# Work ahead of attention: one variant of the raw keys, heads on halves of the array, first attention's data first

## The edit

Of the raw keys TensorE makes only the first variant; the two halves of both layers have a bank each. VectorE swaps the pairs with a shuffle, rotates the 64 rotary rows and writes them once; ScalarE copies the latents out and copies both parts to the place of the other order. The RMS scaling is done on 64 rows, and adding its epsilon moves into ScalarE's square root. The absorbed products of the first layer use the two row halves of the array for even and odd heads, the value-output products its two column halves, without doubled value weights, with four banks and the evictions shared by ScalarE and VectorE. The loads of x and of the first layer's weights are issued ahead of the second layer's, and the first layer is computed first; the masks are built before the layer norm's last step. The scratch tiles are laid out anew. Long runs of removed lines are cut.

```diff
-            L["wkv"] = view(o, 768, "p (e c m) -> p e c m", e=3, c=DC); o += 768
+            L["wkv"] = view(o, 256, "p (c m) -> p c m", c=DC); o += 256
...
         def pe_key_raw(eng, L, K, src, half):
...
+            for c in range(DC):
+                t = eng.matmul(ps[:, K.banks[half], :], L["wkv"][:, c, :], src[:, c, half_of[half]],
+                               start=c == 0, stop=c == DC - 1)
             t.then_inc(K.raw, 1)
         def pe_key_ssq(eng, K, half):
             eng.wait_ge(K.sq, half + 1)
-            eng.matmul(ps[:, 4, :], ones[0:R, :], keytmp[0:R, 1, :], start=True, stop=True).then_inc(K.ssq, 1)
-        def pe_key_tokens(eng, L, K):
+            eng.matmul(ps[0:R, half, :], ones[0:R, 0:R], keytmp[0:R, half, :], start=True, stop=True).then_inc(K.ssq, 1)
+        def pe_key_tokens(eng, L, K, bank, latents):
+            eng.wait_ge(K.latent, latents)
             eng.wait_ge(K.rotated, 2)
             for b in range(NB):
-                t = eng.transpose(ps[:, 4, b * R:(b + 1) * R], L["key"][0:R, 0, b * P:(b + 1) * P], ident[0:R, 0:R])
+                t = eng.transpose(ps[:, bank, b * R:(b + 1) * R], L["key"][0:R, 0, b * P:(b + 1) * P], ident[0:R, 0:R])
             t.then_inc(K.tok_done, 1)
...
+        def dve_key_rope(eng, L, K, half):
+            ts, t4 = half_of[half], "p (b t) -> p b t"
+            raw, own, swapped = ps[R:P, K.banks[half], :], L["key"][R:P, 0, ts], keytmp[R:P, half, :]
+            eng.wait_ge(K.raw, half + 1)
+            eng.stream_shuffle(swapped, raw, swap_pairs).then_inc(K.parts, 1)
+            eng.tensor_tensor(own.rearrange(t4, b=4), raw.rearrange(t4, b=4),
+                              L["cos"][R:P, 0, :].unsqueeze(1).to_broadcast([R, 4, P]), ALU.mult).then_inc(K.parts, 1)
+            eng.wait_ge(K.parts, 2 * half + 1)
+            eng.tensor_tensor(swapped.rearrange(t4, b=4), swapped.rearrange(t4, b=4),
+                              L["sin"][R:P].unsqueeze(1).to_broadcast([R, 4, P]), ALU.mult).then_inc(K.turned, 1)
+            eng.wait_ge(K.parts, 2 * half + 2)
+            eng.wait_ge(K.turned, half + 1)
+            eng.tensor_tensor(own, own, swapped, ALU.add).then_inc(K.rotated, 1)
+        def dve_key_rms(eng, L, K, half):
+            eng.wait_ge(K.root, half + 1)
+            eng.reciprocal(keytmp[0:R, half, :], keytmp[0:R, half, :]).then_inc(K.inv, 1)
+            eng.wait_ge(K.inv, half + 1)
+            eng.scalar_tensor_tensor(L["key"][0:R, 0, half_of[half]], ps[0:R, K.banks[half], :], kv_norm[0:R, :],
+                                     keytmp[0:R, half, :], ALU.mult, ALU.mult).then_inc(K.latent, 1)
+        def act_key_latent(eng, L, K, half):
+            eng.wait_ge(K.raw, half + 1)
+            raw = ps[0:R, K.banks[half], :]
+            eng.activation(L["key"][0:R, 0, half_of[half]], raw, ACT.Copy).then_inc(K.latent, 1)
+            eng.activation(L["key"][R:P, 1, half_of[half]], raw, ACT.Copy).then_inc(K.latent, 1)
+        def act_key_square(eng, K, half):
+            eng.wait_ge(K.raw, half + 1)
+            eng.activation(keytmp[0:R, half, :], ps[0:R, K.banks[half], :], ACT.Square).then_inc(K.sq, 1)
+        def act_key_root(eng, K, half):
+            eng.wait_ge(K.ssq, half + 1)
+            eng.activation(keytmp[0:R, half, :], ps[0:R, half, :], ACT.Sqrt, bias=rms_eps[0:R, :],
+                           scale=1.0 / R).then_inc(K.root, 1)
+        def act_key_place(eng, L, K, half, latent=False):
+            ts = half_of[half]
+            eng.wait_ge(K.rotated, half + 1)
+            eng.activation(L["key"][0:R, 1, ts], L["key"][R:P, 0, ts], ACT.Copy).then_inc(K.placed, 1)
+            if latent:
+                eng.wait_ge(K.latent, half + 1)
+                eng.activation(L["key"][R:P, 1, ts], L["key"][0:R, 0, ts], ACT.Copy).then_inc(K.placed, 1)
+        def act_key_tokens(eng, L, K, bank):
             eng.wait_ge(K.tok_done, 1)
-            eng.activation(L["kvn"], ps[:, 4, :].rearrange("p (b r) -> p b r", b=NB), ACT.Copy).then_inc(K.tok, 1)
+            eng.activation(L["kvn"], ps[:, bank, :].rearrange("p (b r) -> p b r", b=NB), ACT.Copy).then_inc(K.tok, 1)
...
+        keysX, keysA = Keys("X", (5, 6)), Keys("A", (7, 4))
+        VO_BANK = (5, 6, 7, 4)
         normA = Norm("nA")
-        s_ch1 = sem("dve_chain1")
         LA, LX = layer["A"], layer["X"]
+        ABSX_BANK = (6, 2)
+        def vo_evacuate(eng, n):
+            name, m = ("A", n) if n < 4 else ("X", n - 4)
+            dst, src = layer[name]["wvo"][:, 2 * m:2 * m + 2, :], ps[:, VO_BANK[n % 4], :].rearrange("p (q f) -> p q f", q=2)
+            eng.wait_ge(vo_done, n + 1)
+            if n % 2:
+                eng.tensor_copy(dst, src).then_inc(vo_out["dve"], 1)
+            else:
+                eng.activation(dst, src, ACT.Copy).then_inc(vo_out["act"], 1)
...
                 load(eng, "krX", wkvcT[0:R, :], a["X_kvcT"])
-                load(eng, "krX", wkr2[0:R, :], a["X_kr2"])
+                load(eng, "krX", wkr[0:R, :], a["X_kr"])
+                load(eng, "kvX", LX["wkv"][:, :, 0:R], a["X_kvc"])
+                load(eng, "seg", small[:, 0:NB].bitcast(i32), a["seg"])
+                load(eng, "x", x, a["x"])
+                load(eng, "kvA", LA["wkv"], a["A_wkv"])
+                load(eng, "kvA", kv_norm, a["A_norm"])
+                load(eng, "ropeA", rope["A"][0], a["cosA"])
+                load(eng, "ropeA", rope["A"][1], a["sinA"])
+                load(eng, "absA", wqnT, a["A_qnT"])
+                load(eng, "absA", kbT, a["A_kbT"])
                 load(eng, "ctx", ctxT0, a["ctxT"])
-                load(eng, "kvX", LX["wkv"][:, 0, :, 0:R], a["X_kvc"])
-                load(eng, "kvX", LX["wkv"][:, 1, :, R:P], a["X_kvc"])
                 load(eng, "ropeX", rope["X"][0], a["cosX"])
                 load(eng, "ropeX", rope["X"][1], a["sinX"])
-                load(eng, "x", x, a["x"])
                 load(eng, "absX", wuqT, a["X_uqT"])
                 load(eng, "absX", wukT, a["X_ukT"])
...
+                load(eng, "voA", wvT["A"], a["A_vT"])
+                load(eng, "voA", wo["A"], a["A_o"])
                 load(eng, "voX", wvT["X"], a["X_vT"])
                 load(eng, "voX", wo["X"], a["X_o"])
-                load(eng, "voA", wvT["A"], a["A_vT"])
-                load(eng, "voA", wo["A"], a["A_o"])
                 load(eng, "qX", LX["wq"][0:QC, 0].rearrange("p (q e) m -> p q (e m)", e=2)[:, :, R:P + R], a["X_qr"])
                 load(eng, "qX", LX["wdq"], a["X_dq"])
                 for c in range(DC):
                     load(eng, "qA", LA["wq"][:, c].rearrange("p (q e) m -> p q (e m)", e=2)[:, :, R:P + R],
                          a["A_qr"][:, c])
-                load(eng, "seg", small[:, 0:NB].bitcast(i32), a["seg"])
                 load(eng, "gate", gate_w, a["E_gate"])
                 load(eng, "gate", gate_b, a["E_gate_b"])
...
             @block.vector
             def _(eng):
-                ch = Chain(eng, s_ch1)
                 eng.wait_ge(kr_done, 1)
...
+                eng.tensor_copy(LX["wkv"][:, :, R:P], ps[:, 0, 0:DC * R].rearrange("p (c m) -> p c m", c=DC)).then_inc(kr_ready, 1)
                 loaded(eng, "x")
-                normA.dve(eng)
-                loaded(eng, "kvA", "ropeA")
-                dve_keys(eng, ch, LA, keysA, True)
+                normA.dve_begin(eng, 0)
                 loaded(eng, "seg")
                 eng.wait_ge(s_const, 12)
                 eng.tensor_copy(small[:, 16:16 + NB], small[:, 0:NB].bitcast(i32)).then_inc(s_seg, 1)
@@ -426,104 +440,120 @@
                     eng.tensor_scalar(maskX[:, b, :], maskX[:, b, :], small[:, 16 + b:17 + b], None,
                                       ALU.subtract).then_inc(s_seg, 1)
                 flat = maskX.rearrange("p b t -> p (b t)")
-                late = view(rawA, 1024)
                 eng.wait_ge(s_seg, 1 + NB)
-                eng.wait_ge(absA_done, 4)
                 eng.tensor_scalar(late, flat, 0.0, NEG, ALU.is_gt, ALU.mult).then_inc(s_seg, 1)
                 eng.wait_ge(s_seg, 2 + NB)
                 eng.tensor_scalar(flat, flat, -8.0, NEG, ALU.is_lt, ALU.mult).then_inc(s_seg, 1)
                 eng.wait_ge(s_seg, 3 + NB)
                 eng.tensor_tensor(flat, flat, late, ALU.add).then_inc(s_seg, 1)
-                for n in range(H):
-                    L, p = (LX, n) if n < 8 else (LA, n - 8)
-                    eng.wait_ge(vo_done, n + 1)
-                    eng.tensor_copy(L["wvo"][R:P, p, :], ps[R:P, 2 + n % 2, D:2 * D]).then_inc(vo_odd, 1)
+                normA.dve_end(eng, 0)
+                loaded(eng, "kvA", "ropeA")
+                for half in range(2):
+                    dve_key_rope(eng, LA, keysA, half)
+                loaded(eng, "ropeX")
+                for half in range(2):
+                    dve_key_rope(eng, LX, keysX, half)
+                for half in range(2):
+                    dve_key_rms(eng, LA, keysA, half)
+                for n in range(1, H // 2, 2):
```

(204 more changed lines are left out.)

10 lines of the change are left out of this document (1 added, 9 removed).

## The program it belongs to

```python
# first attention (A): 16 heads, h = layernorm(x)
kv = x @ wkv_a
kv_c, k_pe = (kv[..., :KV_RANK], kv[..., KV_RANK:])            # 64 and 64
kv_dec = (rms_norm(kv_c, kv_norm_w) @ wkv_b).reshape(B, S, H, QK_NOPE + V_HEAD)
k_pe = apply_rope(k_pe)                                        # pairs (2i, 2i+1)
...
out = jnp.einsum('bhqk,bkhd->bqhd', attn, v).reshape(B, S, H * V_HEAD)
return out @ out_proj_w
# second attention (X): keys from ctx_2048
kv_c = kv @ W_kvc
k_nope = (kv_c @ W_uk).reshape(b, lk, H, HD)
v = (kv_c @ W_uv).reshape(b, lk, H, HD)
k_rope = _rope(kv_c @ W_kr, lk)
good = (k_ids <= qs) & (k_ids >= qs - LOOKBACK)
```

## Where the time went without the edit

| what | us |
|---|---|
| median of 3 runs (lowest, highest) | 941.7 (939.58, 941.96) |
| the profiled execution's own time | 941.22 |
| its span | 939.5 |
| PE busy in the span | 761.6 (81%) |
| DVE busy | 728.4 (78%) |
| ACT busy | 537.9 (57%) |
| POOL busy | 521.4 (55%) |
| first block ends, next block's first load is issued | 82.83 |

### Its profile

The page is one execution under the profiler, slowest core; times in us unless marked ns, Lnnn a source line. Parts: engine busy times, 40 slices in busy tenths (PEclk is TensorE's granted clock), DMA queues, the critical chain, the costliest instruction groups (busy, mean ns, idle before and its releaser), DMA issues. The chain is left out here.

```text
span 939.5 us, 14653 instructions
## 1 busy us (share of the span) xinstructions
PE 761.6 (81%) x4330; PEld 545.1 (58%) x4333; DVE 728.4 (78%) x1554; ACT 537.9 (57%) x1381; POOL 521.4 (55%) x541
## 2 busy tenths in 40 slices
PE   6798999999999988459999717977999999950265
PEld 2467888888888876247777503335555555540133
DVE  1484878789889887567777676678999999779887
ACT  0223555556556555236666442798899788218185
POOL 1001768777777776135555177825888788523211
PEclk9779999999999999759999957988999999985576
DMA  8804400000000040045455523021232232010000
GB/s 285 295 0 175 185 1 2 1 7 2 7 7 1 8 192 7 12 171 179 145 148 142 108 81 98 2 91 46 90 112 90 90 108 94 1 45 0 1 17 29
DMA packets 30077, 72.20 MB, mean 77 GB/s; under 512 B 5648, under 2 KB 19728, under 8 KB 27504
## 3 DMA queue, kind: packets, MB, share of 16 engines
q1 hardware_dynamic: 25392, 58.67, 17.4%
q0 software_dynamic: 4608, 12.59, 5.6%
HBM read 60.70 MB, written 10.55 MB: 76 GB/s over the span
## 5 line engine op out<-in xcount | busy, mean ns | idle before, releaser
L1815 POOL TENSOR_TENSOR arena<-arena 128x1024 f32<-128x1024 f32 x63 | 148.5, 2386 | 43.1 <-DVE arena L1737 43.1
L1737 DVE TENSOR_TENSOR_SCAN arena<-arena,ps 128x1024 f32<-128x1024 f32 x64 | 143.7, 2277 | 11.4 <-PE ps L1462 7.3
L1483 PE MATMUL ps<-arena 128*128 128x512 f32 x256 | 120.1, 592 | 0.0
L812 ACT ACTIVATE arena<-arena 128x128 f32<-128x128 f32 x256 | 98.8, 390 | 12.4 <-DVE arena L736 12.2
L615 PE MATMUL ps<-arena 128*128 128x128 f32 (+1 forms) x768 | 100.5, 281 | 0.8 <-PEq L346 0.8
L1044 POOL DMA_INDIRECT arena<-tokens,arena x64 | 62.4, 975 | 69.5 <-PE ps L1072 51.5
L615 PEld LDWEIGHTS ps<-arena 128*128 128x128 f32 (+1 forms) x768 | 91.4, 193 | 13.7 <-issue 12.1
L820 ACT ACTIVATE arena<-ps 128x512 f32<-128x512 f32 x64 | 38.2, 597 | 87.7 <-PE ps L634 87.7
L1610 ACT ACTIVATE arena<-arena 128x1016 f32<-128x1016 f32 x64 | 72.3, 1135 | 19.1 <-DVE arena L1737 19.0
L1625 ACT ACTIVATE arena<-arena 128x256 f32<-128x256 f32 x192 | 81.3, 494 | 0.1
L863 POOL TENSOR_TENSOR arena<-arena 128x512 f32<-128x512 f32 x64 | 66.6, 1041 | 21.5 <-DVE arena L742 21.5
(11 more groups left out here) (319 smaller groups left out, 1670.6 us busy)
## 6 DMA issues: line engine op xcount, KB each, us to landing
arena<-c_rows SPq DMA_DIRECT2D x32, 512.0 KB, 3.5
arena<-in_E_gu SPq DMA_DIRECT2D x8, 1024.0 KB, 11.9
expert_out<-arena SPq DMA_DIRECT2D x64, 128.0 KB
arena<-in_E_dn SPq DMA_DIRECT2D x1, 4096.0 KB, 12.2
arena<-in_ctxT SPq DMA_DIRECT2D x2, 1024.0 KB, 4.9
arena<-in_X_o SPq DMA_DIRECT2D x1, 2048.0 KB, 19.4
arena<-in_A_o SPq DMA_DIRECT2D x1, 2048.0 KB, 26.7
arena<-in_F_w SPq DMA_DIRECT2D x2, 1024.0 KB
```

The source lines that it names most:

```text
L812: t = eng.activation(pr[:, i % 3, j, :], sm[:, d, j, :], ACT.Exp, bias=negm[:, d, j:j + 1], scale=SCALE[slots[i][0]], accum_out=rsum[:, i ...
L1483: t = eng.matmul(ps[:, 2 * k + r, :], ident, half(hC[s % 4], r), start=False, stop=n == ST - 1)
L1737: eng.tensor_tensor_scan(hst[s % 4], dA[s % 4], psD[s % 2].rearrange("p k m -> p (k m)"), 0.0, ALU.mult, ALU.add).then_inc(h_ready, 1)
L1815: eng.tensor_tensor(hC[s % 4], hst[s % 4], Csb[i % 4], ALU.mult).then_inc(hC_ready, 1)
```

## On the chip

The kernel now needs 2.9% less time.

The changed kernel took 913.51 us (median of 4 runs, 912.13 to 914.24), the kernel before 941.44 us (median of 4): a ratio of 0.9705, 95% interval [0.9687, 0.9723], 27.9 us less. The profiled span fell from 939.5 to 911.7 us; TensorE's mean granted clock over it was 0.894 before and 0.899 after. The first block ends, and the next block's first load goes out, at 54.28 us instead of 82.83: 28.55 us earlier. Behind that point the kernel takes 911.7 - 54.28 = 857.4 us, before it took 939.5 - 82.83 = 856.7. So the whole gain was made in the block, and all but 0.7 us of it was kept.

What follows compares the result with a forecast made beforehand. The first block bounds the gain, VectorE pacing it: raw half at 24, rotations 11, scalings 8, then 1, 10, 1 and 1.5 give 56.5 instead of 82.8 us; 26 less from 941.7 makes 915 us, range 905 to 924.

Steps and rivals of the forecast that it cites:

- All engines leave the block together, so what it loses comes off the kernel: First block, before the next block's first load at 82.83 us: its loss shortens the kernel unless a later stage returns it.
- VectorE sets the pace from 24 to 43 us: First block, after the first raw half at 24: four rotations make 11 us, two reciprocals with scalings 8, so 43.
- Two raw variants less are 19 us of TensorE work, partly overlapped: Raw keys in the first block: 16 of 48 records stay, some 19 us less TensorE work, part of it overlapped.
- The value-output products should fall from 14.1 to 10 us: Fused value and output weights, first block: two heads on two column halves, 64 records from 14.1 to about 10 us.
- The end at 56.5 us: First block's end: 43, token turns 1, fused weights 10, last eviction 1, half clock 1.5; 56.5 instead of 82.8 us.
- an allowance for half clock: First block's path estimate: 1.5 us added for stretches at half clock.
- the earlier start of the first layer: First block: x issued about 2 us earlier, its statistics no longer behind the other layer's keys; no separate gain given.
- Less clock in attention from less idle time ahead of it, the way to 945 us: Attention stage: TensorE granted less clock, losing some 29 us, ending near 945 us; chance of slower 0.03.

## Afterwards

### Why the prediction was right, and what it sized wrongly

**The main cause.** The block ahead of attention ends 28.55 us earlier (54.28 against 82.83 us), and most of that comes from the new way of making keys: with the old way put back alone, in the new order of layers, the kernel took 928.57 us against 913.51, 15.1 us more, and the block ended 17.6 us later. Full-width value-output products put back alone cost 5.1 us (block end 6.5 us later), the old order of the layers alone 4.7 us (block end 4.5 us later). The three block ends add up to 17.6 + 6.5 + 4.5 = 28.6 of 28.55 us. So close a sum is luck: the parts interact, the old order's 4.5 us hold some 1.8 us of half clock, and ordering the absorbed products by row half moved the block's end by another 3.2 us. Not tested apart are the new place of the masks, the four banks and the shared evictions; in the kernel before, TensorE waited 0.73 us for VectorE's first copy of these products, behind the masks.

**All engines leave the block together, so what it loses comes off the kernel: right.** 857.4 us follow the block after the change, 856.7 before it. In six kernels with one part of the change put back or reordered, this rest was 854.6 to 860.0 us in one profile each, so a few microseconds of it come and go whatever the block does, and the measured times follow the block ends only to within some 3 us.

**VectorE sets the pace from 24 to 43 us: right.** Four rotations were forecast at 11 us and two scalings at 8; they ran from 24.03 to 34.82 and from 34.85 to 43.0. The starts were right too: x at 9 us (statistics from 8.39), first raw half at 24 (24.03). The sum could be made before the run since each operation but the shuffle has a duration in the kernel before, and since the reciprocal was priced at its old 3.35 us though its rows were halved. The shuffle, priced at 0.69 like the others, took 0.73. One of these hits is partly luck: VectorE was free to normalise at 16.16 and not 17, but TensorE began the norm's turns only at 17.52, behind the first chunk of absorbed products, so the raw keys started at 21.90, where 16.16 plus the old 5.0 would give 21.2.

**Two raw variants less are 19 us of TensorE work, partly overlapped: right.** The records went from 28.1 to 7.1 us, 21.0 less. With as much TensorE work as two more variants put back alone (13.7 us, at full clock), and VectorE's work left small, the block ended 10.1 us later and the kernel took 922.32 us, 8.8 more. The old way as a whole costs 15.1. The other 6 us are then left for VectorE's additional products and scalings, the banks that the next half waits for, and the sequence of TensorE's parts, which were not tested apart.

**The value-output products should fall from 14.1 to 10 us: the right mechanism, mis-sized.** They took 9.15, and that with their first 3.89 us at a granted clock of 0.50. At full clock a bank of eight records was finished every 0.86 us, 0.43 for four, where 0.86 was the full-width rate (a bank of four records every 0.86 us) and 0.65 the forecast, taken from one lone pair of products in attention. In a long row the two halves overlap fully. The start of the fall was mis-sized too: the 64 records before took 3.45 us for the first eight, mostly at half clock, and 12.32 for the rest, 15.8 and not 14.1. That it is overlap, and not narrower weights, was shown by sorting the same products by column half: 13.44 us instead of 9.15. The Trainium skill ("TensorE: Matmul & The Clock Gate", Part 3: Packing small matmuls) says that small matmuls addressed to different tiles of the array run concurrently. The trace agrees, 9.15 against 13.44 us.

**The end at 56.5 us was 2.2 us late.** Token turns, value-output products, last eviction and an allowance for half clock were forecast at 13.5 us behind 43; they took 54.28 - 43.0 = 11.3. Two sizes were off, in opposite directions. At full clock the products would have taken about 7 us instead of 10 (an estimate: with the layers in the old order, the second 32 of them took 3.67 us at a granted clock of 1.00). And half clock cost more than the 1.5 us allowed, by the same estimate about 2.5: 9.15 - 7 in the products, and 1.11 us for the eight token turns, where eight such turns took 0.72 us at full clock in the kernel before. TensorE was granted half clock from about 35 to 48 us. Up to 43 us that cost nothing, as its wait for VectorE's last scaling, 1.71 us long, still ended last.

**What the forecast left out.** It gave the earlier start of the first layer as one of three changes and never priced the row halves of the absorbed products. Sorting these by row half, everything else kept, took the kernel to 916.83 us, 3.3 more: the first chunk, which waits for its weights till 13.91 us, stands ahead of the layer norm's turns, on the path. And the earlier start of the first layer's raw keys, by 15.9 us, looks like the largest item in a comparison of the traces, while the old order put back by itself cost 4.7, part of it half clock.

**Less clock in attention from less idle time ahead of it, the way to 945 us: it did not come.** Over the 240 us behind the block TensorE was busy 236.2 us at a mean granted clock of 0.99 before, and 236.1 us at 0.99 after. Over the whole span the clock was 0.894 and 0.899.

### What to carry to other kernels

In a stage that all engines leave together, write the new path as a chain of operations with durations from the old trace, and let the engine without gaps set the pace. How much earlier a step starts is not what its new place is worth: move it back alone and read the end of the stage. Small matmuls on different row or column halves paid in full only when neighbours in the instruction stream alternated between the halves; ordered by column half, the same instructions took 13.44 us instead of 9.15.

### What the runs showed of the hardware

- Row halves of the array ran at the same time, as column halves did: 32 records of 64x64 products took 2.00 us in turn and 3.39 us sorted by half. In the kernel before, all on one row half, 16 such records took 2.00 us. Sorted by half the loss is a factor of 1.7, not 2; why was not tested.
- Two column halves in turn gave twice the full-width rate: four records in 0.43 us against 0.86.
- A reciprocal of 512 f32 columns took 3.34 us on 64 partitions and 3.35 on 128, against 0.69 us for an addition: 4.9 times. The Trainium skill says in "VectorE: DVE Perf Modes" (First, the fixed hardware budget) that the reciprocal is done by iterated divide operations with a repeat count of 8. No run here shows the inside of it; the measured factor is 4.9.
- The first matmuls of the block ran at half rate although the granted clock of the stretch reads 1.00: the first chunk of absorbed products took 3.68 us, the same 32 records later 2.00. With the second layer first, 8 raw-key records took 6.68 us at the start, 0.84 each, against 0.43 once TensorE had run for a while. This stretch did not end at the same time in each execution: in the changed kernel the raw keys ran at the full rate from their first record at 21.90 us, while with the value-output products sorted, the same program up to there, the half rate lasted till about 25.5 us, and the raw keys took 9.03 us instead of 7.13. So a comparison of single profiles of this block is uncertain by about that much.
- Half clock came in different stretches of the same work: at 35 to 48 us after the change, from 20 us on with the second layer first (0.55 over 20 to 30 us), and with the raw products tripled not before 50 us. What decides it was not tested.
